# Expert routing by groups of four batches, x1 kept in place, attention without a loop

**Trace summary.** The page is one execution under the profiler, slowest core; times in us unless marked ns, Lnnn a source line. Parts: engine busy times, 40 slices in busy tenths (PEclk is TensorE's granted clock), DMA queues, the critical chain, the costliest instruction groups (busy, mean ns, idle before and its releaser), DMA issues. The chain is left out here.

```text
span 1353.6 us, 32803 instructions
## 1 busy us (share of the span) xinstructions
PE 988.4 (73%) x9667; PEld 777.6 (57%) x9761; DVE 889.2 (66%) x2082; ACT 697.4 (52%) x1684; POOL 813.7 (60%) x958
## 2 busy tenths in 40 slices
PE   3557778767788777877878878876518999999800
PEld 2335656656566555665656656654317888888700
DVE  5565788887899878988788987885434222222176
ACT  2234455444455544645545554554227666666567
POOL 6444467766677666776667766665514555555565
PEclk9688898898899989999888988988759999999955
DMA  1576556765567655676556765572165222222165
GB/s 65 126 151 142 110 130 144 147 153 126 118 144 165 155 121 118 157 151 147 129 118 143 166 146 129 114 172 61 35 177 132 79 72 71 71 70 66 43 197 176
DMA packets 157656, 167.10 MB, mean 123 GB/s; under 512 B 13312, under 2 KB 109840, under 8 KB 157552
## 3 DMA queue, kind: packets, MB, share of 16 engines
q1 hardware_dynamic: 146448, 144.78, 47.4%
q0 software_dynamic: 8640, 17.97, 3.9%
q10 hardware_dynamic: 2464, 3.18, 0.8%
HBM read 95.14 MB, written 66.26 MB: 119 GB/s over the span
## 5 line engine op out<-in xcount | busy, mean ns | idle before, releaser
L553 ACT ACTIVATE p<-ps_exp 128x512 f32<-128x512 f32 x384 | 227.8, 598 | 344.4 <-PE ps_exp L1003 193.9
L685 DVE TENSOR_REDUCE row_max<-ps_max 128x2 f32<-128x512 f32 x256 | 174.4, 682 | 158.6 <-PE ps_max L982 133.4
L1301 POOL DMA_INDIRECT y_dram<-ys,xs x142 | 137.3, 967 | 153.6 <-DVE ys L1466 127.7
L401 POOL TENSOR_TENSOR rope_sum<-rope_cos,rope_sin 128x512 f32<-128x512 f32 x128 | 162.4, 1269 | 91.7 <-DVE rope_sin L729 90.1
L416 POOL TENSOR_SCALAR_AFFINE_SELECT p<-p 128x512 f32<-128x512 f32 x256 | 171.8, 695 | 67.4 <-ACT p L553 66.9
L980 PE MATMUL ps_max<-k_stack,q_stack 120*128 120x256 f16 x512 | 109.3, 298 | 125.2 <-DMA k_stack<-scratch 120.2
L450 POOL DMA_INDIRECT xs_dram<-x,row_no x128 | 129.3, 1010 | 32.5 <-issue 31.0
L1539 PE MATMUL ps_y<-w_sb,hid 128*128 x1136 | 144.3, 280 | 0.4 <-DMA w_sb<-w 0.4
L1455 DVE TENSOR_TENSOR xs_split<-xs,xs_split 128x256 f16<-128x256 f32 x71 | 30.2, 425 | 166.6 <-ACT xs_split L1340 166.6
L1539 PEld LDWEIGHTS ps_y<-w_sb,hid 128*128 128x128 f32 x1136 | 132.1, 192 | 3.9 <-issue 0.6
L980 PEld LDWEIGHTS ps_max<-k_stack,q_stack 120*128 120x128 f16 x512 | 47.0, 109 | 146.6 <-DMA k_stack<-scratch 61.1
(11 more groups left out here) (190 smaller groups left out, 2400.3 us busy)
## 6 DMA issues: line engine op xcount, KB each, us to landing
scratch<-parts SPq DMA_DIRECT2D x64, 640.0 KB, 9.9
k_stack<-scratch SPq DMA_DIRECT2D x32, 512.0 KB
q_stack<-scratch SPq DMA_DIRECT2D x32, 512.0 KB
xs<-xs_dram SPq DMA_DIRECT2D x71, 132.0 KB, 2.2
q_stack<-scratch SPq DMA_DIRECT2D x32, 256.0 KB
k_stack<-scratch SPq DMA_DIRECT2D x32, 256.0 KB
y<-y_dram SPq DMA_DIRECT2D x32, 256.0 KB, 3.3
x_in<-x SPq DMA_DIRECT2D x32, 128.0 KB, 9.6
```

The costliest lines, as they stand in the source:

```text
L401: g.tensor_tensor(rope_sum[:, s], rope_cos[:, s], rope_sin[:, s], ALU.add).then_inc(sum_done, 1)
L553: a.activation(dst, ps_exp[:, u % 2], ACT.Exp, scale=SCALE).then_inc(exp_done, 1)
L685: v.tensor_reduce(row_max[:, 1, h:h + 2], ps_max[:, u % 2].rearrange("p (h t) -> p h t", h=2), AX.X, ALU.max).then_inc(max_done, 1)
L1301: g.indirect_dma_start(out=y_dram, out_offset=bass.IndirectOffsetOnAxis(ap=xs[:, b.slot, r, C:C + 1].bitcast(I32), axis=0), in_=ys[:, b.sl ...
```

**Old kernel.**

| what | value |
|---|---|
| time, median of 3 runs | 1366.74 us (1361.62 to 1369.95) |
| span of the profiled execution | 1353.6 us |
| PE / DVE / ACT / POOL busy over the span | 73% / 66% / 52% / 60% |
| busy in 600 to 800 us (attention), of 200.00 us | PE 160.93, DVE 169.16, ACT 103.01, POOL 138.26 |
| granted clock, DMA share, GB/s in 600 to 800 us | 0.90, 0.62, 141 |
| busy in 1000 to 1280 us (experts), of 280.00 us | PE 260.73, DVE 71.86, ACT 182.72, POOL 134.47 |
| DMA `x_all<-x` in attention | 128.0 KB a batch, 8.9 us to landing |

**Task.**

```python
x = L0_attn_x                                        # (32, 256, 128)
x = layernorm(x + attention(x))                      # causal, 16 heads, kv rank 32, q rank 64, rope 32
logits = x @ gate_w.T                                # 8 experts
top_w, top_i = top_k(softmax(logits), 2)             # ties go to the lower index
top_w = top_w / (top_w.sum(-1) + 1e-9)
h = gelu(einsum('td,ndh->tnh', x, w1) + b1)          # 128 -> 512
out_all = einsum('tnh,nhd->tnd', h, w2) + b2
x = layernorm(x + sum over the two chosen experts of out_all * top_w)
```

**Patch.** The loop over attention steps is gone: `all_steps` writes out all of them, with one step more at the end (back=-5). Routing is done for groups of four batches (the last groups have 2, 1 and 1) by 11 short operations: maximum, equality, a code by index, maximum of the code, and the same again without the first choice. x1 is written straight into `x1_all`, whose rows now have room for the token number; only the second copy has a ring, of 8. The counts of a group are made by one series of matmuls. The same replacement of `ranks` by `seconds` reaches the expert stage, where one operation falls away. Core of the diff:

```diff
-RANKING = 9
-PLACING = 5
+GROUPS = [(4 * k, 4) for k in range(7)] + [(28, 2), (30, 1), (31, 1)]
+RT = 4 * RB
+KEEP = 8
+CHOOSING = 11
+PLACING = 4
...
+def all_steps(eng, nb, step, back=-5, ahead=4, ring=RING):
+
+    def fixed(t):
+        def at(d):
+            b = t + d
+            return Batch(b, b // ring, b % ring, b % 2) if 0 <= b < nb else None
+        at.t = t
+        return at
+
+    for t in range(-ahead, nb - back):
+        step(fixed(t))
...
-        earlier = sb("earlier", [P, E, E], F32)
-        ids = sb("ids", [P, 2, RB * NB], I32)
+        order = sb("order", [P, E], F32)
...
-        x1 = sb("x1", [P, RING, 2, RB, ROWLEN], F32)
+        x1_second = sb("x1_second", [P, KEEP, RB, ROWLEN], F32)
...
-                    if b := at(-2):
-                        wait(sp, x1_made, 2 * b.idx + 2)
-                        sp.dma_start(x1_all[:, bass.ds(b.idx * RB, RB)], x1[:, b.slot, 0, :, 0:C]).then_inc(x1_kept[b.slot], 16)
...
-                run_steps(sp, NB, step)
-                for s in range(RING):
-                    wait(sp, x1_kept[s], 16 * len(range(s, NB, RING)))
+                all_steps(sp, NB, step)
...
+                def second_ids(b):
+
+                    wait(pool, scattered[b.idx % KEEP], 64 * (b.idx // KEEP))
+                    g.iota(x1_second[:, b.idx % KEEP, :, C:C + 1].bitcast(I32), pattern=[[P, RB], [0, 1]],
+                           base=N + b.idx * RB * P, channel_multiplier=1).then_inc(ids_set, 1)
+
...
-                    placings, copies = counts(pool, PLACING * b.idx + PLACING, b.idx + 1)
+                    first, count = GROUPS[group_of(b.idx)]
+                    pool.wait_ge(placed, PLACING * group_of(b.idx) + PLACING)
                     pool.wait_ge(consts_made, NCONSTS)
-                    wait(pool, placed, placings)
-                    wait(pool, x1_copied, copies)
+                    if k:
+                        pool.wait_ge(x1_copied, b.idx + 1)
+                        pool.wait_ge(ids_set, b.idx + 1)
                     for r in range(RB):
+                        rows_ = x1_second[:, b.idx % KEEP, r] if k else x1_all[:, b.idx * RB + r]
+                        t = (b.idx - first) * RB + r
                         g.indirect_dma_start(
-                            out=xs_dram, out_offset=bass.IndirectOffsetOnAxis(ap=row_no[:, b.slot, k, r:r + 1], axis=0),
-                            in_=x1[:, b.slot, k, r], in_offset=None).then_inc(scattered[b.slot], 16)
+                            out=xs_dram,
+                            out_offset=bass.IndirectOffsetOnAxis(ap=row_no[:, group_of(b.idx) % 4, k, t:t + 1], axis=0),
+                            in_=rows_, in_offset=None).then_inc(scattered[b.idx % KEEP], 16)
...
+                def scattered_at(t):
+
+                    for g_, (first, count) in enumerate(GROUPS):
+                        if 0 <= t - (first + count + 4) < count:
+                            b = t - (first + count + 4) + first
+                            yield Batch(b, b // RING, b % RING, b % 2)
...
                     act.wait_ge(logits_ready, b.idx + 1)
-                    wait(act, ranked, RANKING * b.idx)
                     src = ps_out[:, 0:RB * E].rearrange("p (r e) -> p r e", r=RB)
-                    copy(score[:, :, :], src).then_inc(logits_copied, 1)
-                    copy(logits[:, bass.ds(b.idx * RB, RB), :], src).then_inc(logits_copied, 1)
+                    copy(logits[:, b.idx * RB:(b.idx + 1) * RB, :], src).then_inc(logits_copied, 1)
 
                 def x1_copy(b):
 
                     wait(act, x1_made, 2 * b.idx + 2)
-                    wait(act, scattered[b.slot], 64 * b.turn)
-                    copy(x1[:, b.slot, 1, :, 0:C], x1[:, b.slot, 0, :, 0:C]).then_inc(x1_copied, 1)
+                    wait(act, scattered[b.idx % KEEP], 64 * (b.idx // KEEP))
+                    copy(x1_second[:, b.idx % KEEP, :, 0:C], x1_all[:, b.idx * RB:(b.idx + 1) * RB, 0:C]).then_inc(x1_copied, 1)
...
-
-                    wait(dve, x1_kept[b.slot], 16 * b.turn)
-                    wait(dve, scattered[b.slot], 64 * b.turn)
-                    v.tensor_copy(x1[:, b.slot, :, :, C].bitcast(I32), ids[:, :, bass.ds(b.idx * RB, RB)]).then_inc(ids_set, 1)
                     for r in range(RB):
-                        v.tensor_scalar(x1[:, b.slot, 0, r, 0:C], resid[:, r], mean_var[:, r, 0:1], rstd1[:, r:r + 1],
+                        v.tensor_scalar(x1_all[:, b.idx * RB + r, 0:C], resid[:, r], mean_var[:, r, 0:1], rstd1[:, r:r + 1],
                                         ALU.subtract, ALU.mult).then_inc(x1_made, 1)
 
-                def compare(b):
-                    dve.wait_ge(logits_copied, 2 * b.idx + 1)
-                    wait(dve, ranked, RANKING * b.idx)
-                    f, e = (score[:, :, :].unsqueeze(a).broadcast_to([P, RB, E, E]) for a in (2, 3))
-                    v.tensor_tensor(above[:, :, :, :], f, e, ALU.is_gt).then_inc(ranked, 1)
-                    v.tensor_tensor(no_less[:, :, :, :], f, e, ALU.is_ge).then_inc(ranked, 1)
-
-                def break_ties(b):
-                    wait(dve, ranked, RANKING * b.idx + 2)
-                    v.tensor_tensor(no_less[:, :, :, :], no_less[:, :, :, :],
-                                    earlier[:, :, :].unsqueeze(1).broadcast_to([P, RB, E, E]), ALU.mult).then_inc(ranked, 1)
-
-                def rank_above(b):
-                    wait(dve, ranked, RANKING * b.idx + 3)
-                    v.tensor_tensor(above[:, :, :, :], above[:, :, :, :], no_less[:, :, :, :], ALU.max).then_inc(ranked, 1)
-
-                def rank_of(b):
-                    wait(dve, ranked, RANKING * b.idx + 4)
-                    v.tensor_reduce(rank[:, :, :], above[:, :, :, :], AX.X, ALU.add).then_inc(ranked, 1)
-
-                def picks(b):
-
-                    wait(dve, ranked, RANKING * b.idx + 5)
-                    wait(dve, counted, b.idx)
-                    wait(dve, placed, PLACING * b.idx)
-                    v.tensor_scalar(member[:, :, :], rank[:, :, :], 1.5, None, ALU.is_lt).then_inc(ranked, 1)
-                    for k in range(2):
-                        v.tensor_scalar(pick[:, k], rank[:, :, :], float(k), None, ALU.is_equal).then_inc(ranked, 1)
-                    v.tensor_copy(ranks[:, bass.ds(b.idx * RB, RB), :], rank[:, :, :]).then_inc(ranked, 1)
-
-                def place_of(b):
-
-                    dve.wait_ge(counted, b.idx + 1)
-                    wait(dve, placed, PLACING * b.idx)
-                    v.tensor_tensor(place[:, :, :], ps_proj[:, 0:RB * E].rearrange("p (r e) -> p r e", r=RB),
-                                    next_row[:, :].unsqueeze(1).broadcast_to([P, RB, E]), ALU.add).then_inc(placed, 1)
-                    wait(dve, placed, PLACING * b.idx + 1)
-                    v.tensor_tensor(next_row[:, :], ps_proj[:, RB * E:(RB + 1) * E], next_row[:, :], ALU.add).then_inc(placed, 1)
-
-                def picked_of(b):
-                    wait(dve, placed, PLACING * b.idx + 2)
-                    wait(dve, ranked, RANKING * b.idx + RANKING)
-                    v.tensor_tensor(picked[:, :, :, :], pick[:, :, :, :],
-                                    place[:, :, :].unsqueeze(1).broadcast_to([P, 2, RB, E]), ALU.mult).then_inc(placed, 1)
-
-                def row_no_of(b):
-                    wait(dve, placed, PLACING * b.idx + 3)
-                    wait(dve, scattered[b.slot], 64 * b.turn)
-                    v.tensor_reduce(row_f[:, :, :], picked[:, :, :, :], AX.X, ALU.add).then_inc(placed, 1)
-                    wait(dve, placed, PLACING * b.idx + 4)
-                    v.tensor_copy(row_no[:, b.slot], row_f[:, :, :]).then_inc(placed, 1)
+                def choose(g, part):
+
+                    first, count = GROUPS[g]
+                    n_ = RB * count
+                    done = CHOOSING * g
+                    lg = logits[:, first * RB:first * RB + n_, :]
+                    sec = seconds[:, first * RB:first * RB + n_, :]
+                    cell = [P, n_, E]
+                    tops, codes = (a[:, 0:n_].unsqueeze(2).broadcast_to(cell) for a in (top, code))
+                    orders = order[:, :].unsqueeze(1).broadcast_to(cell)
+                    hits, rests = hit[:, 0:n_], rest[:, 0:n_]
+                    if part == 0:
+                        dve.wait_ge(logits_copied, first + count)
+                    else:
+                        dve.wait_ge(chosen, done + part)
+                    if part == 0:
+                        dve.wait_ge(consts_made, NCONSTS)
+                        ins = v.tensor_reduce(top[:, 0:n_], lg, AX.X, ALU.max)
+                    if part == 1:
+                        ins = v.tensor_tensor(hits, lg, tops, ALU.is_equal)
+                    if part == 2:
+                        ins = v.tensor_tensor(hits, hits, orders, ALU.mult)
+                    if part == 3:
+                        ins = v.tensor_reduce(code[:, 0:n_], hits, AX.X, ALU.max)
```

(175 more changed lines are left out.)

33 lines of the change are left out of this document (17 added, 16 removed).

**After the run.** The edit saved 3.4% of the run time.

The changed kernel takes 1322.57 us, the median of 4 runs (1317.29 to 1325.59), against 1364.18 us (1360.99 to 1369.95) of the kernel before in the same set: a ratio of 0.9664, 95% interval 0.9617 to 0.9710. About 42 us are gone.

What follows compares the result with a forecast made beforehand. It took each batch's wait for k_stack as the path and the loop's turns as the main cost: 37 us plus 15 is 52, less 6 for the end, so 1366.7 - 46, about 1321 us, range 1285 to 1353.

Steps and rivals of the forecast that it cites:

- the cycle of a batch runs through the wait for k_stack: Attention step: in every one of 12 batches TensorE waits for k_stack to return from the scratch, 2.6 us on average.
- a lighter VectorE mostly waits there: Attention routing: VectorE gets over 3 us a step lighter, little of it on the path, so it mostly waits longer.
- writing out the loop would save 37 us: Attention loop: every step takes 26.4 us once written out, saving 1.2 us on each of 31, or 37 us.
- the 128 KB DMA of x1 and VectorE's relief would give 15 us together: Attention steps: the x1_all write leaving the DMA queues and lighter VectorE save 0.5 us a step, 15 us over 31.
- the end would cost 6 us: End of attention: the extra step, with the serial chain of choices behind the last batch, adds 6 us.
- nothing else moved: Whole kernel: the prediction said only attention changes and gave no term for tile addresses.
- a longer idle might lower TensorE's clock, a way to the other side: Head of each step: lower TensorE clock, part of a slower case reaching 1373 us; slower was given 0.06.

**Why the prediction came out where it did.**

The main cause of the measured 42 us (1364.18 to 1322.57) is where the tiles that DMAs write lie in SBUF, the memory on the chip. By making other tiles larger and smaller, the change moved `parts`, `k_stack` and `q_stack` from 224 bytes past a multiple of 512 onto a multiple. An unused tile of 288 bytes that moves them the same way in the kernel before, with every tile behind it and nothing else, takes that from 1363.98 to 1299.83 us, and one of 224 bytes that undoes it in the changed kernel takes that from 1322.57 to 1381.77. All that the diff is about, with the old offset kept, costs time: 1381.77 us is 1.07% above the kernel before (interval 0.45 to 1.70%). The way it works shows in the cycle that sets a step: a step cannot begin before k_stack is back from DRAM, and the time from the first stack DMA to its arrival, the stack leg, is 14.05 to 14.51 us in all five kernels with the tiles off a multiple of 512, 13.07 to 13.28 us in all six with them on one. A packet of the stacks of 2048 bytes took 179 ns on average before and 162 with the 288 bytes.

The forecast time of 1321 us was within 2 us, and that was luck: errors of tens of microseconds cancelled. Point by point:

- **That the cycle of a batch runs through the wait for k_stack, and that a lighter VectorE mostly waits there: right.** VectorE's busy time fell by 90 us, 2.8 a batch where over 3 was forecast, and TensorE's wait for k_stack grew from 2.6 to 3.2 us a batch. With comparisons put back into the changed kernel, 59 us of VectorE work, it took 1315.41 us and was no slower.
- **That writing out the loop would save 37 us: the step that failed.** It rested on the 10 steps outside the loop averaging 26.1 us against 28.3 inside. But four of them are at the thin end of the pipeline. Taken apart from the DMA issues of the kernel before, the six steps between batches 0 and 6, written out and nearly full, take 28.0 us each, and the last four 23.5. Written out alone, the kernel before takes 14 us less (ratio 0.9896, interval 0.9836 to 0.9955), and 7 us less where the tiles already lie on multiples of 512 (1299.83 to 1292.60, with ranges that overlap, so the difference from 14 is not clear of noise). The 4.75 us in which VectorE stood still at each turn were mostly covered by other waits: with the steps written out, its idle time ahead of the first maxima of 12 batches went from 47.2 to 50.5 us, 50.4 of it now waiting for TensorE's scores.
- **That the 128 KB DMA of x1 and VectorE's relief would give 15 us together: too much.** With x1 copied by ScalarE instead, the kernel before took 7 to 9 us less; with the DMA put back, the changed kernel took no more (1319.55 us). VectorE's relief gave nothing.
- **That the end would cost 6 us: mis-sized.** It cost 21.4 us in the traces, 18.1 of them ahead of the last scatter. I counted one step more and the chain of choices, and not the queue of scatters: in a group of four each batch is scattered 8 steps behind it, not 4, so four batches with four scatters each more than before are left when the steps run out, 16 of 1.26 us, or 20 us. With smaller groups at the end the last scatter came 14.6 us sooner after the last batch, and the kernel took 10 to 14 us less.
- **That nothing else moved: the term that was missing.** The diff makes `x1_all` wider and drops two tiles, which can be read from it; I did not ask what stands behind them. It is worth 59 to 64 us, more than any term of the sum.
- **That a longer idle might lower TensorE's clock, a way to the other side: not seen.** The granted clock from 80 to 850 us was 0.91 before and 0.93 after.

On the addresses the Trainium skill has a rule, in DMA: Bandwidth & Descriptors, How a descriptor splits into AXI transactions: a descriptor is cut at 256 byte boundaries, and one that starts off such a boundary fetches bytes ahead of its start, which cost beats. The trace agrees in the direction, as tiles on a multiple of 64 but off 256 gained only 12 to 13 us of the 64. For 2048 bytes the count of the Trainium skill gives 64 beats on a boundary, 71 at 224 past one and 66 at 64 past, an estimate by which the offset of 224 costs 11%, and one of 64 should have given back five sevenths of it. The stacks' packets of that size took 162, 179 and 175 ns: the 11% are there, but the offset of 64 gave back only a quarter, and of the kernel's time one fifth. The stores' packets of 2560 bytes, which should have paid 9% by the same estimate, paid 1% (115 to 116 ns). The measurement decides. I had taken the rule to mean that 64 past a boundary stays as slow as 224; it is the measured times that come near to this, and not the count.

None of the three tiles was moved without the others and those behind them, and an offset of 256 was not tried. That it is DMA time and not the engines' is seen from the stack leg and the packets, and from VectorE's maxima, which take 680 to 684 ns in every one of these kernels. The step of the kernel before fell by 1.59 us with the 288 bytes (27.62 to 26.03), 1.17 of it in the stack leg. The rest lies between the arrival of k_stack and the next first stack, where the engines work, and what shortened that is not shown. The granted clock, 0.91 before and 0.94 with the 288 bytes from 80 to 850 us, may have a part in it.

What is left between the changed kernel and the one that has only the written-out steps and the 288 bytes (1322.57 and 1292.60 us, and 33.3 us between their spans) is the end, 24.3 us, and 0.32 us a step, 10 us, with 0.8 gained at the start. For the 0.32 us a step the likely cause is the negated maxima, an operation of VectorE on 128x32 elements that takes 864 ns instead of 168. They stand at the end of a batch's maxima, and the kernel with comparisons put back has them at 168 ns and a step of 25.65 us; that was not tested by itself. The negated maxima are long because they now meet an addition of 128x512 on GpSimd: the 24 of 32 that overlap one take 744 to 1468 ns and end within 52 ns after it, and the other 8 take 168 to 182 ns. Before, a comparison of 1.05 us ahead of them kept them clear of it.

**What to carry to other kernels.**

Before crediting a change with its time, compare the addresses of the tiles that DMAs read and write, in both kernels: adding, dropping or widening any tile ahead of them moves them, and here that outweighed the loop, the routing and a DMA together. A control costs one line, an unused tile that puts the old offset back, and aligning the tiles of the busiest DMAs to 512 bytes is worth trying first, as it needs no other change (64 us of 1364 here). And when work is gathered into groups, count what still stands in the queue when the last group is done; groups that shrink towards the end gave 10 to 14 us here.

**What the runs showed of the hardware.**

- The offset of SBUF tiles changed the speed of DMAs with the same shapes. Packets of 2048 bytes from DRAM to SBUF took 179 to 183 ns at 224 past a multiple of 512, 175 at 320 past one, 162 on one; packets of 2560 bytes from SBUF to DRAM 111 to 116 ns wherever they started. The x1 copy of 128 KB took 8.9 us to landing with the tiles off, 7.6 with them on a multiple of 512 (kernel before and kernel before with 288 bytes, medians from 250 to 800 us), though its own source moved only from 192 to 480 bytes past a multiple of 512 and its destination not at all; the likely reason is that what was in flight with it was quicker.
- The negated maxima, 128x32 elements on VectorE, took 168 ns in the kernel before and 864 ns in the changed one, with the same operands. Those that overlapped the addition `rope_sum` on GpSimd took 743 to 1468 ns and ended 36 to 52 ns after it, in both kernels; those that did not took 167 to 182. So taking VectorE operations away can move a delay onto others: of the routing, an operation on 128x64 elements that met the addition took 1.48 us.
- A turn of the loop cost VectorE 4 to 5 us of standstill, but the kernel only 14 us over 7 turns (7 in a second pair, not clear of noise), and with the turns gone VectorE's idle time ahead of the first maxima of 12 batches was no shorter (50.5 us after 47.2): they had been hidden behind waits that were there anyway.
